# Four graph layers on one core: the last two layers' tables, norms and batch sums by groups of seven blocks, and a last chunk of edges with half as many scatters

**Profile.** One profiled execution on the slowest core, in us unless ns is written; L12 is line 12 of the kernel. 1 busy time (PEld: TensorE's weight loads), 2 busy tenths in 40 slices (PEclk: granted clock), 3 DMA queues, 4 the chain that ended last, 5 costly groups with the idle time before them and its releaser, 6 DMA issues.

```text
span 3862.8 us, 103090 instructions
## 1 busy us (share of the span) xinstructions
PE 2703.0 (70%) x42887; PEld 2295.7 (59%) x42887; DVE 2751.0 (71%) x4996; ACT 1823.6 (47%) x3573; POOL 1845.1 (48%) x2034
## 2 busy tenths in 40 slices
PE   3566666666666666666666567778888888849493
PEld 3455555555555555555555466668888888825251
DVE  4788788788888878888877722478888888860505
ACT  1466677676767666766766500034443434400000
POOL 4677777777777777777777000022333323300000
PEclk6699999899999989999998878877777777769796
DMA  7456665666666666666554548534343434337370
GB/s 181 159 202 240 229 228 198 229 228 218 238 221 219 205 244 207 237 236 223 198 187 161 210 180 331 234 122 165 138 165 143 160 139 164 128 124 293 119 298 18
DMA packets 225050, 755.25 MB, mean 196 GB/s; under 512 B 68702, under 2 KB 82846, under 8 KB 218313
## 3 DMA queue, kind: packets, MB, share of 16 engines
q1 hardware_dynamic: 171784, 690.68, 49.0%
q0 software_dynamic: 52800, 57.90, 5.1%
HBM read 433.12 MB, written 315.25 MB: 194 GB/s over the span
## 4 chain that ended last, share of the span: by engine, by line
PE 33%; DVE 21%; POOL 15%; DMA 11%; issue 10%; ACT 7%; SPq 2%; DVEq 0%; POOLq 0%; ACTq 0%
POOL cells L2231 15%; PE ps L1420 7%; DMA RB<-cells 5%; PE ps L1844 5%; PE ps L1456 3%; DMA cells<-empty 3%; PE ps L1794 3%; DVE r_hot L2516 2%; ACT TA L2399 2%; DVE hot L2517 2%; ACT MB L1887 2%; PE ps L1835 2%; DVE MB L2009 2%; DMA AR<-adj 2%; PE ps L2290 2%
## 5 line engine op out<-in xcount | busy, mean ns | idle before, releaser
L2231 POOL DMA_INDIRECT cells<-rows,idx x1628 | 1577.8, 969 | 553.1 <-issue 488.3
L2399 ACT ACTIVATE TA<-ps 128x512 fp8e4<-128x512 f32 x1225 | 675.5, 600 | 516.5 <-PE ps L2294 509.0
L2294 PE MATMUL ps<-hot,r_hot 128*128 128x256 fp8e4 x2450 | 418.1, 288 | 483.6 <-DVE hot L2517 462.5
L2294 PEld LDWEIGHTS ps<-hot,r_hot 128*128 128x128 fp8e4 x2450 | 200.3, 101 | 616.9 <-DVE hot L2517 542.0
L2516 DVE TENSOR_TENSOR r_hot<-ps,RB 128x512 fp8e4<-128x512 f32 (+1 forms) x637 | 422.3, 663 | 156.9 <-DMA RB<-cells 152.6
L1926 POOL TENSOR_TENSOR step<-ext 50x129 f32<-50x129 f32 x49 | 50.5, 1030 | 962.3 <-ACT ext L1895 962.3
L2517 DVE TENSOR_TENSOR hot<-ps,RB 128x512 fp8e4<-128x512 f32 (+1 forms) x637 | 419.4, 658 | 0.0
L2396 ACT CAST TD<-ps 128x512 fp8e4<-128x512 f32 (+1 forms) x637 | 363.5, 571 | 54.1 <-PE ps L2290 16.0
L2290 PE MATMUL ps<-hot 128*128 128x128 fp8e4 x2450 | 250.3, 225 | 183.3 <-ACT TA L2399 176.7
L2528 DVE SCALAR_TENSOR_TENSOR Y<-ps,Y 128x512 f16<-128x512 f32 (+1 forms) x343 | 216.6, 632 | 194.0 <-ACT Y L2414 192.0
L1876 ACT COPY HK<-ps 128x476 f32<-128x476 f32 (+1 forms) x392 | 179.4, 523 | 270.4 <-PE ps L1794 264.3
(11 more groups left out here) (275 smaller groups left out, 4969.3 us busy)
## 6 DMA issues: line engine op xcount, KB each, us to landing
AR<-adj SPq DMA_DIRECT2D x196, 800.0 KB, 10.1
cells<-empty SPq DMA_DIRECT2D x49, 1750.0 KB
RB<-cells SPq DMA_DIRECT2D x49, 1750.0 KB, 7.8
xe<-edge_attr SPq DMA_DIRECT2D x73, 704.0 KB
d_hots<-hot SPq DMA_DIRECT2D x49, 800.0 KB
r_turned<-TA SPq DMA_DIRECT2D x49, 800.0 KB
adj<-TA SPq DMA_DIRECT2D x49, 800.0 KB
d_turned<-TD SPq DMA_DIRECT2D x49, 800.0 KB
```

The source lines that it names most:

```text
L2231: g.indirect_dma_start(out=cells, out_offset=bass.IndirectOffsetOnAxis(ap=idx[c % 4][0:m, u:u + 1], axis=0), in_=rows[c % 4][0:m, u, :], i ...
L2294: last = pe.matmul(ps_fill[f % 2][:, at:at + 2 * P].rearrange("p (k n) -> p k n", k=2), r_hot[g % 3][:, k, :], ident_and(i % 2, t), start= ...
L2399: act.activation(TA[:, i % 2, :, t1 * P:(t1 + m) * P].rearrange("p k (t n) -> p t k n", n=P), ps_fill[f % 2][:, 0:2 * P * m].rearrange("p ...
```

**Starting point.**

| | us |
|---|---|
| median of 3 runs | 3864.9 |
| the profiled execution's own time | 3864.72 |
| its span | 3862.8 |
| edge stage: last block sum taken (VectorE) | ends 2179.6 |
| attention: last block sum taken | ends 3401.4 |
| first pass of the last layer, TensorE | 3452.1 to 3598.3 |
| second pass of the last layer, TensorE | 3649.0 to 3794.0 |
| VectorE's last operation | ends 3851.9 |
| stores of the result: first issued, second one's issue ends | 3852.0, 3858.8 |
| one group of a pass, from a hand-over to VectorE to the next | 20.5 |
| strided sum over 49 blocks (128 x 3136 to 128 x 64), VectorE | 5.38 |
| GpSimd's scatters, 1628 of them | 1577.8 busy, and 488.3 between them |
| VectorE idle for RB in the edge stage, 26 times | 152.6 |

**Computes.**

```python
x = _layernorm(x + L0(x, edge_attr, edge_index))          # message passing with edge features
x = _layernorm(x + L1(x, edge_index))                     # two graph convolutions, 64 -> 32 -> 64
x = _layernorm(x + L2(x, edge_attr, src, dst))            # attention, 4 heads of 16; L2 adds its own input too
x = _layernorm(x + L3(x, edge_index))
# L3:
def gcn_conv(x, src, dst, W, b):
    xw = x @ W
    deg = jnp.zeros((x.shape[0],), x.dtype).at[dst].add(1.0) + 1.0
    dinv = jax.lax.rsqrt(deg)
    norm = dinv[src] * dinv[dst]
    agg = jnp.zeros_like(xw).at[dst].add(norm[:, None] * xw[src])
    return agg + (dinv * dinv)[:, None] * xw + b
def batchnorm(x, gamma, beta):
    mu, var = x.mean(axis=0), x.var(axis=0)
    return gamma * (x - mu) * jax.lax.rsqrt(var + EPS) + beta
h = leaky_relu(batchnorm(gcn_conv(x, src, dst, W1, b1), gamma1, beta1), 0.01)
h = leaky_relu(batchnorm(gcn_conv(h, src, dst, W2, b2), gamma2, beta2), 0.01)
```

**Modification.**

1. The last chunk of edges is laid on 62 partitions x 11 instead of 31 x 22, and so has 11 scatters.
2. The test on the size of Z, two operations over all of Z after the edge stage, becomes two small reductions of each block's 64 values where the block's sum is taken, and one test of 2 x 49 numbers.
3. Ahead of the first pass of the last layer: residual add, mean and centring go by groups of seven blocks, with the squares on ScalarE. The table uses a fixed scale (a normed value is at most 8), so there is no peak. It is made by groups: VectorE scales, ScalarE casts the high part, VectorE makes the low part, and TensorE waits for each group.
4. Inside each pass VectorE sums values and squares of each group (values shifted by the mean of the first group); after the last group one total over the partitions gives mean and variance, which become a slope and an offset. The peak of the second pass's table is bounded from the slope, the offset and the largest magnitudes, also kept in the pass. Normalising and the table go by groups.
5. After the second pass normalising, adding, mean and centring go by groups, squares on ScalarE, and the result is stored in groups.

```diff
-    LAST = (E - (CHUNKS - 1) * EC) // U
+    LASTU = U // 2
+    LAST = (E - (CHUNKS - 1) * EC) // LASTU
...
-                for u in range(U):
+                for u in range(chunk_units(c)):
                     g.indirect_dma_start(out=cells, ...)
...
                 for t in range(NB):
+                    if n0 >= 2 and k == 0 and t % GROUP == 0:
+                        pe.wait_ge(S("table_ready"), 4 + (n0 - 2) * RANGES + t // GROUP + 1)
...
             for k in range(RANGES):
                 collect(k)
+                if n0 >= 2 and k == 2:
+                    pe_total(pe, ps[:, 7, 0:D], nt[:, 0, :])
...
-            do(TS(LT[:, :, :], Z[:, :, :], 6.0e4, None, ALU.is_lt))
-            do(dve.tensor_reduce(oks[:, 5:6], LT[:, :, :].rearrange("p b f -> p (b f)"), AX, ALU.min))
+            do(TS(z_most[:, 0, :], z_most[:, 0, :], 6.0e4, None, ALU.is_lt))
+            do(TS(z_most[:, 1, :], z_most[:, 1, :], BIG, None, ALU.is_lt))
+            do(dve.tensor_reduce(oks[:, 5:6], z_most[:, :, :].rearrange("p a b -> p (a b)"), AX, ALU.min))
...
+            def low_table(n, k):
+                b0 = k * GROUP
+                dve.wait_ge(S("group_kept"), (n + 1) * RANGES + k + 1)
+                TT(T2[:, b0:b0 + GROUP, D:2 * D], T[:, b0:b0 + GROUP, :], T2[:, b0:b0 + GROUP, 0:D], ALU.subtract).then_inc(S("table_ready"), 1)
+            def norm_statistics(n, prepare):
...
+                for k in range(RANGES):
+                    prepare(b0)
+                    do(dve.tensor_reduce(m[:, b0:b0 + GROUP], x, AX, ALU.add))
+                    do(TS(m[:, b0:b0 + GROUP], m[:, b0:b0 + GROUP], 1.0 / D, None, ALU.mult))
+                    do(TT(x, x, over(m[:, b0:b0 + GROUP], D), ALU.subtract))
+                    tell("group_ready")
+                    if k > 0:
+                        take_squares(k - 1)
...
+            def add_statistics(n, k):
+                b0 = k * GROUP
+                t, square = T[:, b0:b0 + GROUP, :], LT[:, b0:b0 + GROUP, :]
+                to = acc if k == 0 else part
+                if k == RANGES - 1:
+                    do(TS(T[:, NB - 1, :], T[:, NB - 1, :], real[:, 0:1], None, ALU.mult))
+                do(dve.tensor_reduce(to[:, 0:D], t.rearrange("p b f -> p f b"), AX, ALU.add))
+                do(TT(square, t, t, ALU.mult))
+                do(dve.tensor_reduce(to[:, D:2 * D], square.rearrange("p b f -> p f b"), AX, ALU.add))
+                if k > 0:
+                    do(TT(acc, acc, part, ALU.add))
+                if n == 0:
+                    do(dve.tensor_reduce(most if k == 0 else away, t.rearrange("p b f -> p f b"), AX, ALU.max, apply_absolute_value=True))
+                    if k > 0:
+                        do(TT(most, most, away, ALU.max))
...
+            def normalise(k, slope, offset):
+                t = T[:, k * GROUP:(k + 1) * GROUP, :]
+                do(TT(t, t, row(slope, GROUP), ALU.mult))
+                do(TT(t, t, row(offset, GROUP), ALU.add))
+                do(STT(t, t, 0.01, t, ALU.mult, ALU.max))
...
+            for k in range(RANGES):
+                b0 = k * GROUP
+                t = T[:, b0:b0 + GROUP, :]
+                normalise(k, slope, offset)
+                STT(t, t, scale, over(dis[:, b0:b0 + GROUP], D), ALU.mult, ALU.mult).then_inc(S("group_ready"), 1)
+                if k > 0:
+                    low_table(1, k - 1)
+            low_table(1, RANGES - 1)
...
+                dve.wait_ge(S("z_taken"), i + 1)
+                dve.tensor_reduce(z_most[:, 0, i:i + 1], Z[:, i, :], AX, ALU.max)
+                dve.tensor_reduce(z_most[:, 1, i:i + 1], Z[:, i, :], AX, ALU.add)
```

More of the change, by code:

```diff
@@ L1041, in gnn_kernel @@
     NU = NB * UNITS
-    assert FULLB == NB - 1 and (E - (CHUNKS - 1) * EC) % U == 0 and 0 < LAST < P
+    assert FULLB == NB - 1 and (E - (CHUNKS - 1) * EC) % LASTU == 0 and 0 < LAST <= P
     PRO, PIECES = 4, 7
@@ L1105, in gnn_kernel @@
         real = sb("real", [P, 1])
+        z_most = sb("z_most", [P, 2, NB])
         lin_in = [sb(f"lin_in{n}", [P, 3, P]) for n in range(LIN)]
@@ L1223, in chunk_parts, with chunk_units, put_before @@
             return P if c < CHUNKS - 1 else LAST
+        def chunk_units(c):
+            return U if c < CHUNKS - 1 else LASTU
+        def put_before(k, c):
+            return 16 * sum(chunk_units(n) for n in range(k, c + 1, 4))
         BIASES = ("L0_gnn_M_b", "L0_gnn_U_b", "L1_gnn_b1", "L1_gnn_b2", "L2_gnn_bias", "L3_gnn_b1", "L3_gnn_gamma1",
@@ L1434, in weigh @@
                 last.then_inc(S("weighed"), 1)
-            pe.wait_ge(S("table_ready"), n0 + (2 if n0 < 2 else 3))
+            if n0 < 2:
+                pe.wait_ge(S("table_ready"), n0 + 2)
             for k in range(RANGES):
                 collect(k)
+                if n0 >= 2 and k == 2:
+                    pe_total(pe, ps[:, 7, 0:D], nt[:, 0, :])
                 if k > 0:
@@ L1582, in sync_after_edges @@
             sync_pass(sp, 3)
-            sp.wait_ge(S("result"), 1)
-            sp.dma_start(out[0:FULLB * P, :].rearrange("(b p) f -> p b f", p=P), X[:, 0:FULLB, :]).then_inc(S("out"), 16)
+            for k in range(RANGES):
+                b0, b1 = k * GROUP, min((k + 1) * GROUP, FULLB)
+                sp.wait_ge(S("result"), k + 1)
+                sp.dma_start(out[b0 * P:b1 * P, :].rearrange("(b p) f -> p b f", p=P), X[:, b0:b1, :]).then_inc(S("out"), 16)
             sp.dma_start(out[FULLB * P:N, :], X[0:LASTN, FULLB, :]).then_inc(S("out"), 16)
-            sp.wait_ge(S("out"), 32)
+            sp.wait_ge(S("out"), 16 * (RANGES + 1))
             sp.sem_inc(S("main_done"), 1)
@@ L1609, in pe_after_edges, with act_squares @@
             for n in range(2):
-                pe_peak(pe)
+                if n == 1:
+                    pe_peak(pe)
                 pe_pass(pe, 2 + n)
-                for m in range(2):
-                    pe_total(pe, ps[:, 7, 0:D], nt[:, 0, :])
+                pe_total(pe, ps[:, 7, 0:2 * D], lin_in[1][:, 0, :])
             pe.sem_inc(S("main_done"), 1)
             general_branch(pe, general_pe)
+        def act_squares(act, n):
+            for k in range(RANGES):
+                b0 = k * GROUP
+                act.wait_ge(S("group_ready"), 3 * n * RANGES + k + 1)
+                act.activation(LT[:, b0:b0 + GROUP, :], X[:, b0:b0 + GROUP, :], ACT.Square).then_inc(S("group_kept"), 1)
         def act_after_edges(act):
@@ L1628, in act_after_edges @@
             act_attention(act)
+            act_squares(act, 0)
             root(act, NB)
             for n in range(2):
+                for k in range(RANGES):
+                    b0 = k * GROUP
+                    act.wait_ge(S("group_ready"), (n + 1) * RANGES + k + 1)
+                    act.copy(T2[:, b0:b0 + GROUP, 0:D], T[:, b0:b0 + GROUP, :]).then_inc(S("group_kept"), 1)
                 act_pass(act, 2 + n, 0)
                 root(act, D)
+            act_squares(act, 1)
             root(act, NB)
@@ L1687, in dve_after_edges, with add_attended, weigh_normed @@
             dve_attention(dve)
-            layer_norm(dve, 0, NB)
+            def add_attended(b0):
+                x = X[:, b0:b0 + GROUP, :]
+                do(STT(x, x, 2.0, ZD[:, b0:b0 + GROUP, 0:D], ALU.mult, ALU.add))
+                do(TT(x, x, row(bias[:, 4, :], GROUP), ALU.add))
+            def weigh_normed(b0):
+                STT(T[:, b0:b0 + GROUP, :], X[:, b0:b0 + GROUP, :], PEAK / 8.0, over(dis[:, b0:b0 + GROUP], D), ALU.mult, ALU.mult).then_inc(S("group_ready"), 1)
+            def low_table(n, k):
+                b0 = k * GROUP
+                dve.wait_ge(S("group_kept"), (n + 1) * RANGES + k + 1)
+                TT(T2[:, b0:b0 + GROUP, D:2 * D], T[:, b0:b0 + GROUP, :], T2[:, b0:b0 + GROUP, 0:D], ALU.subtract).then_inc(S("table_ready"), 1)
@@ new lines, in norm_statistics, with take_squares @@
+            def norm_statistics(n, prepare):
+                m, v = nt[:, 0, 0:NB], nt[:, 1, 0:NB]
+                def take_squares(k):
+                    b0 = k * GROUP
+                    dve.wait_ge(S("group_kept"), 3 * n * RANGES + k + 1)
+                    do(dve.tensor_reduce(v[:, b0:b0 + GROUP], LT[:, b0:b0 + GROUP, :], AX, ALU.add))
+                for k in range(RANGES):
+                    b0 = k * GROUP
+                    x = X[:, b0:b0 + GROUP, :]
+                    prepare(b0)
[5 more added lines that the diff above has]
+                        take_squares(k - 1)
+                take_squares(RANGES - 1)
+                do(TS(v, v, 1.0 / D, EPS, ALU.mult, ALU.add))
+                rsqrt(dve, v, NB)
+                return v
@@ new lines, in dve_after_edges @@
+            acc, shift, most = lin_in[1][:, 0, :], lin_in[1][:, 1, 0:D], lin_in[1][:, 1, D:2 * D]
+            part, away = lin_in[2][:, 0, :], lin_in[2][:, 1, 0:D]
+            def add_statistics(n, k):
+                b0 = k * GROUP
+                t, square = T[:, b0:b0 + GROUP, :], LT[:, b0:b0 + GROUP, :]
```

(95 more changed lines are left out.)

**Estimate beforehand.** GpSimd was to bound the edge stage, TensorE the last layer's passes, VectorE the time between and after them. Savings 5.4 + 4.6 - 1 + 12 + 27.5 + 6.5 - 1 = 54 us: 3811 us (3800 to 3823).

**After the run.** Change in run time: -1.2%.

| | before | after |
|---|---|---|
| median, us | 3863.9 (4 runs, 3861.7 to 3866.4) | 3812.4 (4 runs, 3808.5 to 3823.6) |
| ratio | | 0.9876, 95% interval 0.9854 to 0.9898 |
| the profiled execution's own time | 3864.72 | 3814.51 |
| its span | 3862.8 | 3812.8 |
| VectorE busy in it | 2751.0 | 2779.8 |

The change made the kernel 1.24% faster, 51.5 us between the medians and 50.0 us between the profiled spans. VectorE works 28.8 us more and 306 instructions more than before; the gain isn't less work.

The account below looks back on a forecast made before the run.

Parts of the forecast that it names:

- End of the edge stage: Last block of the edge stage: 11 scatters bring the last RB some 17 us earlier, VectorE gains about 5.4 us.
- The test on Z: After the edge stage: the changed test on Z saves about 4.6 us.
- The small reductions: Edge stage, two per block on VectorE: hide in the waits for RB, except some 1 us at the end.
- First table: Ahead of the last layer's first pass: residual add to TensorE's start falls from 44.5 to about 32.5 us, saving 12.
- Second table: Between the last layer's passes: TensorE starts at about 3621.5, first collection ends near 3641.5 instead of 3669, saving 27.5 us.
- End: After the second pass: batch sums save about 11 us, grouping gives 7 back, stores start some 7 earlier; 6.5 saved.
- The totals inside the passes: Last layer's passes: two more totals inside them cost 1 us.
- The way to slower: Last layer: TensorE, fed by groups, keeps its lower clock through a whole pass, 143 us become 206, kernel 3874 us.
- the two allowances: Costs allowed: 1 us for the small reductions at the edge stage's end, 1 us for two totals inside the passes.

**Why the prediction was right.**

The kernel took 3812.4 us where 3811 was forecast (3800 to 3823), 51.5 us less than before where 54 were forecast. The main cause is overlap in the last layer: TensorE starts on a table's first group while VectorE makes the others, and VectorE makes the batch sums while TensorE works on the pass. With TensorE waiting for each whole table, as before, the changed kernel took 3836.7 us, and its last layer 25.3 us more; with the batch sums done after each pass instead of in it 3845.6 us, and 33.9 us more; with both 3877.8 us, slower than the kernel before (ratio 1.0043, interval 1.0027 to 1.0059). The operations that vanished, the peak searches among them, don't even pay for the work in groups of seven blocks: without the overlap the last layer took 474.8 us against 461.7 before and 415.2 with it.

Point by point:

- End of the edge stage: GpSimd's 11 missing scatters were to bring the last block's row of cells some 17 us earlier, and VectorE, busy with the row before, was to turn that into 5.4 us. The mechanism is right and the size was 4: the row's load was issued 13.5 us earlier (at 2123.4 us, 2136.9 before), and VectorE's starts on the two last blocks' rows lie 31.7 us apart instead of 35.6. Its one-hot operations on the last block come 2.5 us after the last ones of the block before, not at once; the conversion of the block before (Y, 0.69 us) and a wait for ScalarE of 1.5 us stand between them.
- The test on Z was to save 4.6 us and saved 4.6 (8.9 us for it and the residual add, then 4.4). This is read from the two profiles; no run put the test back alone. The small reductions that replace it cost 0.38 us per block, about 19 us of VectorE in all, and hide as forecast: VectorE's idle time for RB, a block's row of cells, fell from 152.6 to 123.2 us, and the next to last block's row started at 2107.0 to 2111.1 in the six profiled kernels that have them, against 2109.5. At the end of the stage 1 us was allowed for them, and it is 0.3 (34.5 us from the last row to the end of the block sums, then 34.9).
- First table: 12 us were forecast. TensorE started 12.3 us earlier, counted from the attention's last block sum, and its first collection (its product of the first adjacency group with the whole table) ended 13.0 us earlier.
- Second table: 27.5 us were forecast, 26.1 measured. The start was met: 24.6 us after the hand-over of the sixth of seven groups to VectorE were forecast, 24.8 measured. What failed is the step after it. VectorE, at 3.3 us a table group against 2.7 to 3 for TensorE, was to set the end of the first collection, 20 us after TensorE's start. Six more groups at 3.3 us are 19.8 us by themselves, so the 20 us leave next to nothing for TensorE's product with the last of them. Measured: VectorE took 3.1 us a group and brought the seventh right behind the sixth, 16.1 us after TensorE's start; TensorE was the slower of the two, with 21.2 us, 3.03 us a group, and ended 5.1 us after the last group was there. It began at its lower clock (granted clock 0.50 up to 3610 us, 4.5 us after its start, then 0.95 over ten microseconds) and needed 21.4 us for the 98 matmuls against 18.7 in later collections. The race is close: with the batch sums alone put after the pass the clock was up sooner (0.76 in the ten microseconds in which the collection began, against 0.50), TensorE waited 0.2 and 0.3 us for two table groups, and the collection took 20.8 us.
- End: 6.5 us were forecast, from 11 saved by the batch sums, 7 given back by the grouping and the stores 7 us earlier, which doesn't add up to 6.5. Measured were 8.0: the batch sums in the pass saved 11.7 (25.8 us from the hand-over of group six to the first normalising operation, then 14.1), and from there to the end, by groups with norm and stores, 3.8 were lost (44.4 us, then 48.2). With that part alone put back to whole operations the last layer took 3.7 us less.
- The totals inside the passes cost 0.2 us each, 0.4 in all, where 1 was allowed.
- The way to slower, a pass at the lower clock throughout because TensorE is fed by groups, didn't happen. The two first collections took 20.5 and 21.2 us (21.2 and 20.0 before), and from there to the hand-over of group six it is 123.8 us in both passes, 123.6 before.

The sum of these stretches is 46.5 us in the last layer and 8.2 for chunk, test and reductions, 54.7 in all, close to the forecast's 54. The medians differ by less, 51.5, and the profiled spans by 50.0, because the stages between, whose code isn't touched, differ from one profile to the next. In the changed kernel's profile the linear stage behind the edge stage took 34.2 us instead of 22.2, and what lies between the test and the end of the attention 8.9 us less; over the seven profiled kernels the first took 22.1 to 34.2 us and the second 1181.3 to 1191.3. That the total came within 1.4 us of the forecast is partly luck: the misses on the chunk (1.4 us too much) and the second table (1.4) are balanced by those on the end (1.5 too little), the first table (1.0) and the two allowances (1.3), and the measured ratio's interval is +-0.22%, 8 us.

That small operations cost more is also what the Trainium skill says (VectorE: DVE Perf Modes, section on the TRN2 errata): an operation on SBUF operands pays a fixed extra latency per instruction, so many small tiles pay it once each. The trace agrees: 3.42 us for 3136 elements per partition and 0.62 for 448, where a seventh would be 0.49.

**What to carry to other kernels.**

Split a whole-array operation into groups only where another engine is waiting for the first group, or where the group's work falls under another engine's; a split alone costs a fixed time per piece. Count the two effects apart: take the changed kernel and put back one wait, and it shows what overlap is worth without touching the arithmetic. Time taken from one engine reaches the end only as far as the next engine is free: 17 us of GpSimd's scatters were worth 4.

**What the runs showed of the hardware.**

The linear stage right behind the edge stage, the same matmuls in every kernel, ran at one of two speeds in seven profiles: 22.1 to 22.3 us from the scaling of Z to the residual add in three of them (the kernel before, and the changed kernel with only the last chunk's layout put back, or only its end put back to whole operations), 34.2 us in four. Busy time and granted clock by stretch, of the changed kernel and then of the one with the chunk's layout put back (columns: stretch and its length in us, busy us and count of TensorE, its weight loads, VectorE, ScalarE and GpSimd, the granted clock as a share of full speed, DMA share, GB/s):

```profile
2172.00:2182.00 10.00, 3.56 (x50) 2.92 (x47) 6.98 (x13) 7.08 (x10) 0.00 (x0) 0.77 0.85 344
2182.00:2192.00 10.00, 10.00 (x51) 10.00 (x50) 2.86 (x10) 3.35 (x7) 0.00 (x0) 0.50 0.79 302
2192.00:2202.00 10.00, 10.00 (x52) 10.00 (x51) 2.14 (x6) 2.64 (x6) 0.00 (x0) 0.50 1.02 420
```
```profile
2172.00:2182.00 10.00, 3.47 (x56) 2.73 (x54) 7.41 (x14) 7.43 (x10) 0.00 (x0) 0.87 0.85 343
2182.00:2192.00 10.00, 9.76 (x74) 9.77 (x75) 4.10 (x15) 4.80 (x11) 0.00 (x0) 0.79 0.80 311
2192.00:2202.00 10.00, 7.96 (x76) 7.82 (x74) 5.09 (x12) 3.62 (x8) 0.00 (x0) 1.00 1.02 419
```

In both TensorE idles 4.5 us ahead of the stage. In one it is then busy without a break and goes on at 1.2 GHz (0.50, also from 2202 to 2212 us) to the stage's end, through all of its 147 matmuls; in the other it is back at 2.4 GHz (1.00) within the first ten microseconds, after some 20 of them, and is then busy for 8.0 of ten. What decides between the two stays open. The edit in the last layer can't be it, and the new chunk of edges alone isn't it, as the changed kernel with only its end put back was fast; but all four slow profiles have the new chunk, and only two profiles are without it. The Trainium skill (TensorE: Matmul & The Clock Gate, Part 1) says that the number of matmuls at the lower clock changes from run to run of the same kernel. The traces agree as far as kernels with the same code in this stage go, with 12 us at stake here.

A second thing is what a wait on VectorE's own last result costs. With such a wait the operations on 448 elements start 0.66 us apart, and without it 0.54, though each is 0.62 long in the profile: the next one begins before the one before has ended. In VectorE's timeline of the changed kernel the scaling of group two (third row) doesn't wait for the table operation of group one (second row) and starts 0.54 us after it; the second row waits for the first:

```profile
3433.17 0.63 DVE L1820 TENSOR_TENSOR X<-X,nt 128x448 f32<-128x448 f32 x1
3433.83 0.62 DVE L1726 SCALAR_TENSOR_TENSOR T<-X,dis 128x448 f32<-128x448 f32 x1
3434.37 0.61 DVE L1820 TENSOR_TENSOR X<-X,nt 128x448 f32<-128x448 f32 x1
...
3801.31 3.83 DVE L1863 TENSOR_TENSOR X<-X,nt 128x448 f32<-128x448 f32 x7
```

The last row is seven such operations of which none waits for another: 3.83 us in all, where 7 x 0.66 would be 4.6. An operation over 49 blocks has one such wait and its seven pieces have seven, so of the 1.2 us that groups add to it 6 x 0.12 = 0.7 us is the wait.

A third is that GpSimd's scatters don't get cheaper with fewer partitions. From start to start one took 1.26 us in a full chunk (128 partitions) and 1.57 us in the last chunk, on 31 partitions before as on 62 after, so that halving their number is what saved GpSimd 17 us.
